# Splitting the row maxima by the upper halves of their words, and holding back fills and first weights

## The chip, the cores and the metric

The kernel runs on one core of one Trainium2 chip. The metric is the device time of one execution in microseconds (us). Three executions of the kernel before were timed; one more was taken with the hardware profiler, and all rows shown here are from it. Engines are named PE (TensorE matmul), PEld (TensorE weight load), DVE (VectorE), ACT (ScalarE), POOL (GpSimd) and SP (SyncE, which only issues DMAs here).

## The reference

B = 32 sequences of S = 128 rows with D = 128 columns go through one cross-attention with 16 heads of 8 columns, and then through a mixture of 8 experts of which each row takes two.

```python
x = x + xattn(layernorm(x), ctx, ctx, Wq, bq, Wk, bk, Wv, bv, Wo, bo)
#   scores = einsum(Qh, Kh) / sqrt(8); attn = softmax(scores); ctx = attn @ Vh; out = ctx @ Wo + bo
x = x + ffn(layernorm(x), w_g, c_fc, c_proj)
#   logits = xf @ w_g.T; top 2 of 8; softmax over the two; rank of each row in its expert by a cumulative sum
#   capacity = 1.25 * N * 2 / 8 = 1280 rows per expert, N = 4096
#   h = relu(buf @ c_fc) ** 2; expert_out = h @ c_proj; gathered, weighted, summed
```

## The kernel before, in words

The kernel has three stages. First, some 50 us of loads and projections. Then the attention, written as steps j = -2 .. 35 by hand: in step j TensorE computes, in this order and interleaved, the scores of block j + 2 for their maxima (scores_for_max, four parts of four heads, bank 0 and 1 in turn), the scores of block j for the exponential (scores_for_exp, four parts), the products with V (times_v) of block j, and the later work of blocks j - 1, j - 2 and j - 3 (context, output projection, normalised rows, router logits). Four blocks are a group; in steps 4r - 2 to 4r + 1 the projections of group r + 2 are put in, one part in each step (u = 0: turn_ctx and half of project_k; u = 1: the other half and project_v; u = 2: turn_x, project_q; u = 3: first_q, rest_q, third_k). Each engine has its own list of instructions per step; they meet by semaphores. Last come the experts: a loop of 256-row chunks, and a combination of the two results of every row.

Q and K are split into three bf16 terms whose products are summed in one bf16 matmul with 48 rows of contraction. They are stored to DRAM as stacks (store_k, store_q) and loaded again in pairs of blocks (load_pair: 384 KB for qs, 384 KB for ks), since the layout changes.

The softmax subtracts each row's maximum. DVE reduces every part of the scores (maxes, L890) to mxt; for block j + 1 it then makes three bf16 parts of the negated maxima in four steps (negative_max: L956, L959, L963, L966); TensorE transposes them (maxima_turned, L1269), ACT copies them to nT (L709), and scores_for_exp adds them through a matmul with pick, a matrix of ones and zeros (L1230). In DVE's list part 0 stands ahead of maxes(ahead, 0), part 1 behind it, then residual (L932), and then parts 2 and 3. The semaphore of part 3, n3, is what maxima_turned waits for.

SP issues its DMAs in the order of its list; a wait holds up all that stands behind it. At steps j = 2, 6, .. 30 it issues a fill of 512 KB of zeros into result_d (L408). From j = 2 to 26, load_pair in the same step, ahead of the fill, waits until s2 is 4j, which is when the scores for the exponential of all blocks before j are computed. At j = 28 and later there is no pair left. Behind the steps it issues load_first(0) and load_second(0, 0), the first expert's weights w1 and w2, 256 KB each (L417, L420).

POOL turns variances to deviations for each step (L580, L583), and scatters normalised rows by indirect DMAs (scatter_unit, L594) when a unit of blocks has been counted. Behind the last of them SP loads rows for the first expert.

Of the kernel before, what the change touches and what calls it, by code (L numbers as in the profile page):

```python
# [35 lines left out]
P = 128  # L36
# [26 lines left out]
def xattn_moe_kernel(nc, x, ctx, Wq, bq, Wk, bk, Wv, bv, Wo, bo, w_g, c_fc, c_proj, out):  # L63
# [39 lines left out]
    with ExitStack() as es:  # L103
# [51 lines left out]
        va = [sb(f"va{i}", [P, H, VW]) for i in range(2)]  # L155
        mxt = [sb(f"mxt{i}", [P, H]) for i in range(2)]
        nrem = sb("nrem", [P, H])
        nparts_pad = sb("nparts_pad", [P, P], BF16)
        nparts = nparts_pad[:, 0:3 * H].rearrange("p (t h) -> p t h", t=3)
        nT = [sb(f"nT{i}", [KC, S], BF16) for i in range(4)]  # L160
# [49 lines left out]
        def part_of_room2(n):  # L210
# [14 lines left out]
            xbo xT_ps cT_ps xT_out cT_out q_ps k_ps v_ps q1 k1 qr_done kr_done q2 k2 q3 k3 v_out q_put k_put  # L225
            s1 mx n1 nr n2 n3 nT_ps nT_out nT_clear pick_made s2 ex av va_in av_out nat rec cn_done cnT_ps cnT_out wo_ps
            x1_done st_done mv_done vare_done rstd_done xs_done xsT_ps xsT_out lg top_done
# [82 lines left out]
        def _(sp):  # L310
# [84 lines left out]
            def step(j):  # L395
                g, u, before_g = projecting(j)
                if j.base % 2 == 0 and j.base >= 0:
                    load_pair(j.base // 2 + 2)
                fill(STEP_FILLS)
                if u == 0 and before_g is not None:  # L400
                    store_q(before_g)
                if u == 1 and g is not None and g.base < NG - 1:
                    load_ctx(g + 1)
                if u == 3 and g is not None:
                    store_k(g)
                if j.base % G == 2 and 0 <= j.base < B:

                    sp.dma_start(res_parts[j.base // G],  # L408
                                 zeros[:].rearrange("p b w -> p (b w)").unsqueeze(1)
                                 .to_broadcast([P, TOP_K * N // P // 4 // NG, 4 * D])).then_inc(s["rfills"], 16)  # L410
# [8 lines left out]
            def load_second(e, i):  # L419
                sp.dma_start(w2[i][:].rearrange("p (n c) -> p n c", n=NF),  # L420
                             c_proj[bass.ds(e, 1)].rearrange("o (n f) c -> (o f) n c", n=NF)
                             ).then_inc(s["w2_in"], 16)

            load_first(0)
            load_second(0, 0)
# [46 lines left out]
        def _(pool):  # L472
# [63 lines left out]
            for part in range(3):  # L536
                pool.wait_ge(s["pick_made"], part)
                pool.affine_select(out=pick[:], in_=pick[:], compare_op=ALU.not_equal, fill=1.0, base=-H * part,
                                   pattern=[[-1, H], [0, S]], channel_multiplier=1).then_inc(s["pick_made"], 1)
# [264 lines left out]
        def _(dve):  # L804
# [78 lines left out]
            def maxes(b, c):  # L883
                if not live(b):
                    return
                dve.wait_ge(s["s1"], b.times(4, c + 1))
                if c == 0:

                    need(dve, s["nr"], b.times(1, -1))
                dve.tensor_reduce(mxt[b.base % 2][:, HC * c:HC * c + HC],  # L890
                                  bank[c % 2][:].rearrange("p (h k) -> p h k", h=HC), AX.X, ALU.max
                                  ).then_inc(s["mx"], 1)
# [55 lines left out]

            def negative_max(b, part):

                if not live(b):
                    return
                if part == 0:
                    need(dve, s["nT_ps"], b.times(1))
                    dve.wait_ge(s["mx"], b.times(4, 4))
                    dve.tensor_scalar(nparts[:, 0, :], mxt[b.base % 2][:], -1.0, None, ALU.mult).then_inc(s["n1"], 1)  # L956
                if part == 1:
                    dve.wait_ge(s["n1"], b.times(1, 1))
                    dve.scalar_tensor_tensor(out=nrem[:], in0=mxt[b.base % 2][:], scalar=-1.0, in1=nparts[:, 0, :],  # L959
                                             op0=ALU.mult, op1=ALU.subtract).then_inc(s["nr"], 1)  # L960
                if part == 2:
                    dve.wait_ge(s["nr"], b.times(1, 1))
                    dve.tensor_copy(nparts[:, 1, :], nrem[:]).then_inc(s["n2"], 1)  # L963
                if part == 3:
                    dve.wait_ge(s["n2"], b.times(1, 1))
                    dve.tensor_tensor(nparts[:, 2, :], nrem[:], nparts[:, 1, :], ALU.subtract).then_inc(s["n3"], 1)  # L966

# [50 lines left out]
            def step(j):  # L1018
                g, u, before_g = projecting(j)
                q = counted(j)  # L1020
                ahead, last, second, third = j + 2, j + (-1), j + (-2), j + (-3)
                negative_max(j + 1, 0)
                maxes(ahead, 0)
                negative_max(j + 1, 1)
                residual(second)
                negative_max(j + 1, 2)
                negative_max(j + 1, 3)
                residual_statistics(second)
# [115 lines left out]
        def _(pe):  # L1144
# [119 lines left out]
            def maxima_turned(b):  # L1264
                pe.wait_ge(s["n3"], b.times(1, 1))
                if b.base < 4:
                    need(pe, s["nT_out"], b.base)
                need(pe, s["xsT_out"], b.times(1, -3))
                pe.transpose(bank[7][:, 0:S // 2].bitcast(BF16), nparts_pad[:], identb[:]).then_inc(s["nT_ps"], 1)  # L1269

# [150 lines left out]
```

## Time and profile before

| what | value |
|---|---|
| three timed runs, median (lowest, highest) | 458.93 us (456.27, 460.6) |
| the profiled execution's own time | 460.69 us |
| span of that execution in the trace | 458.9 us |
| busy: PE, PEld, DVE, ACT, POOL | 80%, 70%, 65%, 49%, 53% of the span |
| HBM read, written | 31.50 MB, 39.26 MB |

Busy shares are averages over three stages with different limits. Matmuls of TensorE overlap, and their ends are modelled, so PE looks nearly always busy in the attention; its waits are easier to read from PEld. In a timeline a bracket gives the idle time of that engine ahead of the instruction, and what ended it; "issue" stands where the profile shows nothing that was waited for.

### The profile page before, as it was taken

Reading aid. Unit: us, or ns where it says so; the run is one execution under the profiler, and the core shown is the slowest. Engines: PE = TensorE matmul, PEld = TensorE weight load, DVE = VectorE, ACT = ScalarE, POOL = GpSimd, SP = SyncE. Lnnn points to the kernel's source line nnn. Section 1 sums busy time; section 2 is a strip of 40 time slices with the busy share of each in tenths; the row PEclk is TensorE's granted clock in tenths of the full one; section 3 lists DMA queues with packets and bytes.
Section 4 is the critical chain, followed back from the end, with each engine's and each line's share of the span. In section 5 each row is a group of like instructions: output and inputs, shape, how many; then the busy total and the mean of one; then the engine's idle time right before and its main releaser. Section 6 shows DMA issues by size and latency. Waiting matters only on the chain.

```text
span 458.9 us, 12476 instructions
## 1 busy us (share of the span) xinstructions
PE 368.4 (80%) x4283; PEld 321.1 (70%) x4283; DVE 300.5 (65%) x920; ACT 222.9 (49%) x508; POOL 241.2 (53%) x351
## 2 busy tenths in 40 slices
PE   2444699999999999999979851499999999999700
PEld 1332487778777777777868640499999999999700
DVE  6742668798888989878867443155555555555547
ACT  2112156565656556465645430265565565565344
POOL 2835513242285675747474777146566566566600
PEclk9999999999999999999999775599999999999955
DMA  5979978999587986759690111523342342341078
GB/s 140 349 232 171 304 232 191 271 244 279 122 204 146 204 168 111 185 131 204 105 214 25 43 38 47 140 83 89 102 126 76 88 127 86 96 126 46 28 271 279
DMA packets 80260, 70.27 MB, mean 153 GB/s; under 512 B 6365, under 2 KB 68071, under 8 KB 80208
## 3 DMA queue, kind: packets, MB, share of 16 engines
q1 hardware_dynamic: 75600, 61.20, 54.1%
q0 software_dynamic: 4608, 8.40, 5.8%
q8 instruction: 30, 0.49, 0.5%
q14 instruction: 22, 0.18, 0.1%
HBM read 31.50 MB, written 39.26 MB: 154 GB/s over the span
## 4 chain that ended last, share of the span: by engine, by line
PE 34%; issue 30%; POOL 22%; DVE 7%; DMA 3%; ACT 1%; SPq 1%; POOLq 1%; DVEq 0%; ACTq 0%
PE bank L1392 15%; POOL slots_d L594 12%; PE bank L1356 4%; PE bank L1357 4%; PE bank L1358 4%; PE bank L1366 2%; DVE xr L1135 2%; POOL vare L580 2%; POOL kp L511 1%; POOL rstd L583 1%; DVE xnA L833 1%; POOL rstdA L497 1%; POOL va L572 1%; POOL qp L516 1%; PE bank L1173 1%
## 5 line engine op out<-in xcount | busy, mean ns | idle before, releaser
L643 POOL DMA_INDIRECT result_d<-rows x80 | 78.5, 981 | 55.5 <-issue 55.2
L890 DVE TENSOR_REDUCE mxt<-bank 128x4 f32<-128x512 f32 x128 | 87.1, 682 | 23.2 <-PE bank L1215 21.4
L699 ACT ACTIVATE pr<-bank 128x512 f32<-128x512 f32 x128 | 75.2, 596 | 42.7 <-PE bank L1230 42.2
L1392 PE MATMUL bank<-w,v_all 128*128 128x128 f32 x640 | 77.6, 275 | 0.0
L1392 PEld LDWEIGHTS bank<-w,v_all 128*128 128x128 f32 x640 | 74.7, 192 | 0.0
L594 POOL DMA_INDIRECT slots_d<-rows,slot x64 | 65.0, 1016 | 17.1 <-issue 16.8
L1229 PE MATMUL bank<-qs,ks 96*128 96x128 bf16 x512 | 70.7, 224 | 2.5 <-issue 2.5
L1230 PE MATMUL bank<-nT,pick 96*128 96x128 bf16 x512 | 70.6, 223 | 0.0
L1101 DVE SCALAR_TENSOR_TENSOR v_all<-bank,v_all 128x512 f32<-128x512 f32 x80 | 54.6, 691 | 22.1 <-ACT v_all L780 20.9
L780 ACT ACTIVATE v_all<-bank 128x512 f32<-128x512 f32 x80 | 47.8, 598 | 17.4 <-PE bank L1358 13.1
L1229 PEld LDWEIGHTS bank<-qs,ks 96*128 96x128 bf16 x512 | 54.9, 108 | 0.2 <-ACT pr L699 0.2
L1215 PE MATMUL bank<-ks,qs 96*128 96x128 bf16 x512 | 51.7, 228 | 3.9 <-DVE mxt L890 2.9
L1230 PEld LDWEIGHTS bank<-nT,pick 96*128 96x128 bf16 x512 | 51.3, 100 | 3.2 <-issue 2.6
L1356 PE MATMUL bank<-bTh,w1h 128*128 128x256 f32 x160 | 49.2, 308 | 0.4 <-DVE bTl L1093 0.4
L1093 DVE TENSOR_TENSOR bTl<-bank,bTh 128x256 fp32r<-128x256 f32 x40 | 17.0, 424 | 48.1 <-ACT bTh L774 45.2
L1215 PEld LDWEIGHTS bank<-ks,qs 96*128 96x128 bf16 x512 | 37.3, 102 | 12.2 <-issue 11.0
L1357 PE MATMUL bank<-bTh,w1l 128*128 128x256 f32 x160 | 45.8, 286 | 0.0
L1358 PE MATMUL bank<-bTl,w1h 128*128 128x256 f32 x160 | 45.7, 286 | 0.0
L580 POOL TENSOR_SCALAR vare<-mv 128x1 f32<-128x1 f32 x32 | 7.3, 227 | 72.8 <-DVE mv L947 72.6
L1242 PE MATMUL bank<-pr,va 128*32 128x128 f32 x1024 | 43.8, 286 | 0.3 <-ACT pr L699 0.2
L788 ACT COPY rows<-bank 128x256 f32<-128x256 f32 x40 | 14.9, 372 | 44.1 <-PE bank L1392 44.1
L1242 PEld LDWEIGHTS bank<-pr,va 128*32 128x32 f32 x1024 | 24.0, 111 | 13.6 <-ACT pr L699 7.8
(135 smaller groups left out, 686.5 us busy)
## 6 DMA issues: line engine op xcount, KB each, us to landing
slots_d<-empty SPq DMA_DIRECT2D x40, 264.0 KB, 7.0
qs<-q_stack_d SPq DMA_DIRECT2D x16, 384.0 KB, 5.9
ks<-k_stack_d SPq DMA_DIRECT2D x16, 384.0 KB, 7.9
rows<-slots_d SPq DMA_DIRECT2D x40, 132.0 KB, 2.8
result_d<-zeros SPq DMA_DIRECT2D x8, 512.0 KB
k_stack_d<-kp SPq DMA_DIRECT2D x8, 384.0 KB, 8.1
q_stack_d<-qp SPq DMA_DIRECT2D x8, 384.0 KB
w<-in_L_ffn_c_fc SPq DMA_DIRECT2D x9, 256.0 KB
```

The lines of the kernel that those rows point to most:

```text
L594: pool.indirect_dma_start(slots_d, bass.IndirectOffsetOnAxis(ap=slot[:, b, k:k + 1], axis=0), rows[:, b, :], None, bounds_check=E * 2 * N ...
L643: pool.indirect_dma_start(result_d, bass.IndirectOffsetOnAxis(ap=br[v % (2 * NCH)][:, t, D:D + 1].bitcast(I32), axis=0), ys[v % NCH][:, t, ...
L699: act.activation(pr[c][:], bank[2 + c % 2][:], ACT.Exp, scale=SCALE).then_inc(s["ex"], 1)
L890: dve.tensor_reduce(mxt[b.base % 2][:, HC * c:HC * c + HC], bank[c % 2][:].rearrange("p (h k) -> p h k", h=HC), AX.X, ALU.max).then_inc(s[ ...
L1215: mm = pe.matmul(bank[c % 2][:, h * S:(h + 1) * S], q_[:, cols], k_[:, cols], start=True, stop=True)
L1229: pe.matmul(to, k_[:, cols], q_[:, cols], start=True, stop=False)
L1230: mm = pe.matmul(to, pick[:, head, :], nT[b.base % 4][:], start=False, stop=True)
L1242: mm = pe.matmul(bank[4][VW * h:VW * (h + 1), to:to + S], wide[:, at:at + VW], pr[c][:, h * S:(h + 1) * S], start=c % 2 == 0, stop=c % 2 == 1,
L1356: pe.matmul(out_, wh, bh, start=first, stop=False)
L1357: pe.matmul(out_, wl, bh, start=False, stop=False)
L1358: return pe.matmul(out_, wh, bl, start=False, stop=last_)
L1392: mm = pe.matmul(bank[6 + i][:, t * D:(t + 1) * D], sq[i][:, f * CH + t * P:f * CH + (t + 1) * P], w2[w][:, f * D:(f + 1) * D], start=f == ...
```

## The change

The maxima are written into the first 16 columns of a tile mr of 128x128 f32. What remains after the upper 16 bits of each word (a bf16 number, its low half cut off) is written into columns 16 to 31, and what remains after the upper halves of those into 32 to 47. TensorE then transposes the upper halves of the whole tile, read as bf16 with a step of two elements. The parts are not negated any more; pick holds -1 in place of 1. Two DVE instructions per block take the place of four, both ahead of residual; mr is double-buffered, and maxes(., 0) waits for the transpose of the block before it. On SP, the fill of results at step j waits for s2 of 4j, and the two loads of the first weights wait for s2 of 128, which is after the last scores for the exponential.

```diff
-        mxt = [sb(f"mxt{i}", [P, H]) for i in range(2)]
-        nrem = sb("nrem", [P, H])
-        nparts_pad = sb("nparts_pad", [P, P], BF16)
-        nparts = nparts_pad[:, 0:3 * H].rearrange("p (t h) -> p t h", t=3)
+        mr = [sb(f"mr{i}", [P, P]) for i in range(2)]
+        high = [m[:].bitcast(BF16).rearrange("p (n two) -> p n two", two=2)[:, :, 1] for m in mr]
@@
                 if j.base % G == 2 and 0 <= j.base < B:
 
+                    sp.wait_ge(s["s2"], j.times(4))
                     sp.dma_start(res_parts[j.base // G],
@@
+            sp.wait_ge(s["s2"], 4 * B)
             load_first(0)
             load_second(0, 0)
@@
-                pool.affine_select(out=pick[:], in_=pick[:], compare_op=ALU.not_equal, fill=1.0, base=-H * part,
+                pool.affine_select(out=pick[:], in_=pick[:], compare_op=ALU.not_equal, fill=-1.0, base=-H * part,
@@
                 if c == 0:
-
-                    need(dve, s["nr"], b.times(1, -1))
-                dve.tensor_reduce(mxt[b.base % 2][:, HC * c:HC * c + HC],
+                    need(dve, s["nT_ps"], b.times(1, -1))
+                dve.tensor_reduce(mr[b.base % 2][:, HC * c:HC * c + HC],
@@
-            def negative_max(b, part):
...
+            def first_rest(b):
+
+                if not live(b):
+                    return
+                i = b.base % 2
+                dve.wait_ge(s["mx"], b.times(4, 4))
+                dve.tensor_tensor(mr[i][:, H:2 * H], mr[i][:, 0:H], high[i][:, 0:H], ALU.subtract).then_inc(s["r1"], 1)
+
+            def second_rest(b):
+
+                if not live(b):
+                    return
+                i = b.base % 2
+                dve.wait_ge(s["r1"], b.times(1, 1))
+                dve.tensor_tensor(mr[i][:, 2 * H:3 * H], mr[i][:, H:2 * H], high[i][:, H:2 * H], ALU.subtract
+                                  ).then_inc(s["r2"], 1)
@@
-                negative_max(j + 1, 0)
+                first_rest(j + 1)
                 maxes(ahead, 0)
-                negative_max(j + 1, 1)
+                second_rest(j + 1)
                 residual(second)
-                negative_max(j + 1, 2)
-                negative_max(j + 1, 3)
                 residual_statistics(second)
@@
-                pe.wait_ge(s["n3"], b.times(1, 1))
+                pe.wait_ge(s["r2"], b.times(1, 1))
@@
-                pe.transpose(bank[7][:, 0:S // 2].bitcast(BF16), nparts_pad[:], identb[:]).then_inc(s["nT_ps"], 1)
+                pe.transpose(bank[7][:, 0:S // 2].bitcast(BF16), high[b.base % 2], identb[:]).then_inc(s["nT_ps"], 1)
```

## Rows read from the trace of the kernel before

**Rows 1.** Busy time by stretch: length, PE, PEld, DVE, ACT, POOL, clock, DMA, GB/s.

```profile
175.00:200.00 25.00, 23.83 (x368) 19.44 (x366) 20.99 (x79) 14.46 (x34) 16.53 (x24) 1.00 0.79 168
250.00:275.00 25.00, 19.16 (x237) 14.70 (x234) 12.44 (x61) 10.32 (x25) 18.16 (x25) 0.76 0.13 43
```

**Rows 2.** Waits from 75 to 225 us: total us, times, longest.

```profile
PEld bank L1275 <- DVE rows L972: 4.3, 11, 0.5
...
PEld bank L1288 <- DVE ohg L983: 2.6, 4, 0.8
...
PEld bank L1269 <- DVE nparts_pad L966: 1.4, 4, 0.4
```

**Rows 3.** Timeline of weight loads in one group of steps: start, length, instruction.

```profile
183.32 0.14 PEld L1275 LDWEIGHTS bank<-ident,rows 128*128 128x128 f32 x1 [0.27 <-DVE rows L972]
...
189.99 0.14 PEld L1275 LDWEIGHTS bank<-ident,rows 128*128 128x128 f32 x1 [0.47 <-DVE rows L972]
...
193.74 0.10 PEld L1269 LDWEIGHTS bank<-identb,nparts_pad 128*128 128x128 bf16 x1 [0.40 <-DVE nparts_pad L966]
...
204.02 0.10 PEld L1288 LDWEIGHTS bank<-ohg,before 128*128 128x128 bf16 x1 [0.41 <-DVE ohg L983]
```

**Rows 4.** Timeline of DVE in one step, behind the residual.

```profile
199.94 0.17 DVE L963 CAST nparts_pad<-nrem 128x16 bf16<-128x16 f32 x1
200.15 0.18 DVE L966 TENSOR_TENSOR nparts_pad<-nrem,nparts_pad 128x16 bf16<-128x16 f32 x1
200.24 0.29 DVE L940 BATCH_NORM_STATS2 st<-xr 128x6 f32<-128x128 f32 x1
```

**Rows 5.** Two of the four instructions: shortest, median, longest ns.

```profile
L956 DVE TENSOR_SCALAR nparts_pad<-mxt x32: 164/175/1027, 51.7 to 255.4; 128x16 bf16<-128x16 f32 x32
...
L966 DVE TENSOR_TENSOR nparts_pad<-nrem,nparts_pad x32: 174/175/177, 53.6 to 256.6; 128x16 bf16<-128x16 f32 x32
```

**Rows 6.** Timeline at the first block, DVE and weight loads.

```profile
51.66 1.03 DVE L956 TENSOR_SCALAR nparts_pad<-mxt 128x16 bf16<-128x16 f32 x1
...
53.84 0.10 PEld L1269 LDWEIGHTS bank<-identb,nparts_pad 128*128 128x128 bf16 x1 [1.30 <-DVE nparts_pad L966]
```

**Rows 7.** Timeline of SP behind the last pair of blocks.

```profile
227.93 1.31 SPq L408 DMA_DIRECT2D result_d<-zeros  x2
229.28 1.03 SPq L417 DMA_DIRECT2D w<-in_L_ffn_c_fc  x1
```

**Rows 8.** Timeline of TensorE, first instructions of steps 26 to 28 and one pause.

```profile
227.67 0.23 PEld L1215 LDWEIGHTS bank<-ks,qs 96*128 96x128 bf16 x4 [0.20 <-issue]
...
233.34 0.23 PEld L1215 LDWEIGHTS bank<-ks,qs 96*128 96x128 bf16 x4 [0.20 <-issue]
...
238.83 0.22 PE L1229 MATMUL bank<-qs,ks 96*128 96x128 bf16 x1 [2.51 <-issue]
...
243.09 0.23 PEld L1215 LDWEIGHTS bank<-ks,qs 96*128 96x128 bf16 x4 [0.20 <-issue]
```

**Rows 9.** Busy time by stretch around two bursts of transfers, columns as above.

```profile
183.00:188.00 5.00, 4.88 (x69) 3.90 (x65) 4.12 (x16) 2.77 (x8) 3.92 (x6) 1.00 0.98 308
...
233.00:238.00 5.00, 3.29 (x45) 2.70 (x46) 4.30 (x19) 1.89 (x5) 3.59 (x6) 1.00 1.04 332
...
240.00:242.00 2.00, 2.00 (x25) 1.67 (x18) 0.00 (x0) 0.63 (x2) 0.98 (x1) 0.50 0.27 81
```

**Rows 10.** Timeline of POOL, first instructions of steps 28 and 31.

```profile
245.77 0.23 POOL L580 TENSOR_SCALAR vare<-mv 128x1 f32<-128x1 f32 x1 [4.74 <-DVE mv L947]
...
264.72 0.22 POOL L580 TENSOR_SCALAR vare<-mv 128x1 f32<-128x1 f32 x1 [2.67 <-DVE mv L947]
```

**Rows 11.** Timeline of ACT, first use of the first weights.

```profile
282.76 0.60 ACT L766 CAST w1h<-w 128x512 fp32r<-128x512 f32 x1
```

**Rows 12.** Transposes, grouped by line: count, busy us, mean ns, idle before.

```profile
L1256 PE MATMUL bank<-ident,cn 128*128 128x128 f32 x32 | 10.9, 342 | 0.9 <-DVE cn L908 0.9
...
L1269 PE MATMUL bank<-identb,nparts_pad 128*128 128x128 bf16 x32 | 7.5, 234 | 2.0 <-DVE nparts_pad L966 1.9
```

More of the change, by code:

```diff
@@ L225, in xattn_moe_kernel @@
             xbo xT_ps cT_ps xT_out cT_out q_ps k_ps v_ps q1 k1 qr_done kr_done q2 k2 q3 k3 v_out q_put k_put
-            s1 mx n1 nr n2 n3 nT_ps nT_out nT_clear pick_made s2 ex av va_in av_out nat rec cn_done cnT_ps cnT_out wo_ps
+            s1 mx r1 r2 nT_ps nT_out nT_clear pick_made s2 ex av va_in av_out nat rec cn_done cnT_ps cnT_out wo_ps
             x1_done st_done mv_done vare_done rstd_done xs_done xsT_ps xsT_out lg top_done
@@ L947, in residual_moments @@
                 dve.bn_aggr(mv[:], st[:]).then_inc(s["mv_done"], 1)
-            def negative_max(b, part):
+            def first_rest(b):
                 if not live(b):
                     return
[L953 to L966, printed above, removed]
+                i = b.base % 2
[8 more added lines that the diff above has]
+                                  ).then_inc(s["r2"], 1)
             def normed(b):
```

## The prediction

> **What bounds the kernel now.** I read the busy time by stretch first. From 50 to some 250 us, the attention, PE is busy nearly throughout and DVE for some 84% [rows 1]: neither has much to spare, and the question is which one waits for the other. Then I read the waits, on the weight loads, since matmuls overlap and hide their own pauses. In the attention TensorE waits for DVE in three places above all, at the normalised rows, the counting matmul and the transposed maxima [rows 2]: together 8.3 us in 150 us, which is 5.5 groups of steps (a group's four steps repeat about every 27 us), so 1.5 us a group. The timeline of one group gives them one by one: 0.27, 0.47, 0.40 and 0.41 us, in its steps u = 0, 1, 2 and 3 [rows 3]. Between them TensorE's order sets the time. Third, I looked for pauses that are none of these. There is one large one: in step 27 TensorE stops in the middle of a part whose only wait stands at its head, for 2.51 us, with nothing that the profile shows to wait for. The step lasts 243.09 - 233.34 = 9.75 us where the one before it, with the same work, lasts 233.34 - 227.67 = 5.67 us [rows 8]: 4.1 us are lost. Part of it is the pause itself; the rest is clock, since the granted clock is down to 0.50 (1.2 GHz) from 240 to 242 us, behind the pause [rows 9]. Last, the chain of what ended last runs over POOL's scatters, then the expert loop, which the change does not touch. In steps 31 to 35 POOL works nearly without a gap, so what counts is when it can begin there, at 264.72 us, behind the mean of that step from DVE [rows 10], which hangs on TensorE. Until then POOL has idle time ahead of it (4.74 and 2.67 us) and sets nothing for long; so time that the attention loses or wins ahead of step 31 reaches the end.
>
> **Two DVE instructions less per block.** Gone are the cast L963 and the subtraction L966; L956 and L959 are replaced by two subtractions of 128x16. Behind the residual L963 starts at 199.94 and the statistics at 200.24 [rows 4], so the two take 0.30 us of DVE's time in each step. For the two that stay I take the 0.175 us of L966, an instruction of the same kind and size, whose 32 lie between 174 and 177 ns, while L956 lies between 164 and 1027 ns [rows 5]. The bounds for the saving: 0.30 us, or the full length of both, 0.17 + 0.18 = 0.35 us [rows 4]. The reading of every second half-word as bf16 by these two is in no row; between free and twice the 0.175 us it could take 0.35 us back, but 16 elements are too few for a stream to matter against an instruction's fixed length, which 128x16 and 128x4 inputs share here, so I take nothing.
>
> Where it lands: in every step DVE waits at maxes(., 0) for TensorE, so savings do not add up over steps, but each step's saving stands ahead of its own wait at the rows or the count. In step u = 2 the wait is at the transpose itself. There the new order counts: the second subtraction follows directly on maxes(., 0), ahead of the residual, and so the parts are there some 0.7 us earlier than now, more than the 0.40 us waited; all of it goes. The others shrink by the smaller of wait and saving: u = 0 0.27, u = 1 0.30, u = 3 0.30. Sum 1.27 us a group, for five groups (steps 2 to 21) 6.35 us. What is late next is mostly ACT's exponentials ahead of times_v; were they to take the whole place of u = 0, 1 and 3, 0.40 x 5 = 2.0 us would be left. With 0.35 us saved it is 0.27 + 0.35 + 0.40 + 0.35 = 1.37 a group, 6.9 us.
>
> **The first block.** L956 takes 1.03 us there, beside POOL's work, and TensorE waits 1.30 us at the transpose [rows 6]. Without the long instruction and the two behind it the parts are there about 1.2 us earlier: 0.86 from L956 being 0.17, and 0.30 for L963 and L966. TensorE has nothing in between. I take 1.2 us; the bounds are 0.4 (the new subtraction is as slow there as L956) and 1.3. In steps 22 to 29 and 30, 31 the waits for DVE are small or POOL's; I take nothing.
>
> **The added wait at maxes(., 0).** It asks for the transpose of the block before, which stands in TensorE's list ahead of the scores that the same instruction waits for anyway. It costs nothing at any speed of the engines. The transpose no longer has to be over before part 0: nothing waited there.
>
> **The strided transpose.** TensorE reads 128 columns as bf16 with a step of two. No row has such a read. The nearest rows are the transpose of the packed tile, 234 ns, and that of a 4-byte tile, 342 ns [rows 12]; the bytes spanned are those of the second. Bounds 0 and 0.11 us x 32 = 3.5 us; a gain is excluded, since it reads no fewer columns. I take 0, as the element type and the count are those of the first. The Trainium skill, page "SBUF — State Buffer", section "Door 1: The DMA port swizzle", says that a step costs nothing while two accesses fall in one 16-byte line, up to 8 elements of bf16; no run so far shows it, and by it the cost would be 0.
>
> **Fills and first weights.** For the fills at j = 2 to 26 the new wait has the value that load_pair, ahead of it in the same step, already waited for: nothing changes there. Only the last fill (step 30) and the two weights change. Now they go out right behind the last pair and the fill of step 26, from 227.93 us on [rows 7]: 768 KB of pairs, 1 MB of fills and 512 KB of weights at once, and the DMA engines are full until about 238 us, with 332 GB/s at the end; the pause of TensorE lies in the tail of that burst. Earlier groups have a burst of 308 GB/s and no pause [rows 9], but less is queued there. My reading: TensorE's next instructions come by DMA, and that fetch stands behind the backlog. With the change the backlog is 768 + 512 KB, 1 MB less, over some 3 us earlier at the rate of the rows. So the pause and the lowered clock behind it go: 4.1 us. POOL's idle 4.74 us ahead of step 28 [rows 10] shows that it can follow: 0.6 us remain. Bounds: 0 (pause stays), 4.1. Who waits behind SP's new waits: behind the fill of step 30 only the weights, behind the weights the loads of expert rows, which come at 290 us. The weights now go out at some 262 us instead of 229 and take some 3 us; they are used at 282.76 [rows 11], less the time gained: some 6 us of cover at least. If that cover were gone, each us late would be a us at the end.
> The rule that speaks against this is in the Trainium skill, page "Runtime: NRT & Kernel Launch", section "Instruction fetch mechanics": crossing a block of instructions costs one bump of a queue and is mostly hidden. By it the pause is no fetch, and stays.
>
> **Sum.** The profiled execution took 460.69 us (span 458.9, so 1.8 lie around it): 460.69 - 6.35 - 1.2 - 4.1 = 449.0 us. It is 1.8 us above the median of the three runs; they spread from 456.3 to 460.6, and I leave this in the range, since the pause need not come in all of them.
>
> **The rivals.**
> *The pause is not the burst's.* Then it stays where it is, or moves: 449.0 + 4.1 = 453.1. For it: one event, and the same rate of transfer elsewhere does no harm [rows 9]; it is also what the rule above gives. Against it: nothing else is near, and it stands alone in 200 us. 0.2.
> *TensorE or ACT takes the place of DVE.* The three smaller waits turn into waits for ACT: 460.69 - 2.0 - 4.1 = 454.6. For it: some of ACT's waits stand just behind DVE's. Against: between these waits and times_v TensorE has projections that it does in the meantime. 0.12.
> *Neither part does what it says*: the waits refill and the pause stays: 460.69 - 2.0 = 458.7, no measurable change. 0.07.
> *The strided transpose is slow* (slower). It stands in TensorE's list in each of 32 steps, and its result is waited for by ACT and the logits. It decides from 11.65 / 32 = 0.36 us each, three times the difference between the two rows of transposes; with 0.5 us, about 449.0 + 16 = 465. 0.06.
> The forecast itself has 0.55.
>
> **How the numbers follow.** A measurement of this kernel can tell about 1%, 4.6 us. Faster by more means under 454.3: the forecast, most of the first rival, half of the second, 0.77 together; within 1%: 0.17; slower: 0.06. The range: below, 6.9 + 1.3 + 4.1 with the 1.8 us of the median gives 446.6, and 444 if the second lowered clock (256 to 262 us) goes as well; above, to the second rival with some of the 3.5 us of the transposes, 456.
>
> **What would show it.** In the profile after: no wait of over 0.1 us at L1269 in the attention; waits for the normalised rows and the count down to under 0.2 us each; a group of four steps of 25.8 instead of 27.1 us; two DVE subtractions of about 175 ns; a mean of about 234 ns at the transpose; no pause marked "issue" in TensorE from 225 to 245 us, clock 1.00 there, step 27 at 5.6 us; POOL's step 31 starting 11 to 12 us earlier and the scatters behind it as long as now; the weights landing ahead of their first use. The forecast is wrong if the group's length does not move, or if a new pause stands behind the fill of step 30 or the weights, where the clock could fall again.

## The result: a third of the forecast gain, and the profile after

Twenty runs of each kernel give 459.08 us before (455.92 to 461.25) and 455.52 after (452.42 to 458.98): a ratio of 0.9936, with a 95% interval of [0.9911, 0.9962]. The change makes the kernel some 3 us faster, where 10 to 11.7 were forecast, and 455.5 lies inside the range but 6.5 us above the predicted 449.0. The profiled execution took 455.69 us (span 453.9) against 460.69.

To see where the gain stayed, I measured every step from one row of ACT to the next of the same kind (`avs<-bank`, once a step), in three profiled executions of each kernel (the one shown and two more, below). "Won" is the mean start before less the mean start after, each stretch by itself:

| stretch | won, us | forecast, us |
|---|---|---|
| up to the end of step 1 | 0.90 | 1.2 |
| steps 2 to 21 (five groups), without the odd steps named below | -0.65 | 6.35 |
| steps 22 to 26 | 0.91 | 0 |
| step 27 | 0.96 | 4.1 |
| steps 28 and 29 | 0 | 0 |
| step 30 | 1.42 | 0 |

The means of the three include some longer steps in the five groups (one step of 7.20 us where its like last 6.18, and two smaller ones), so by step 26 they show 0.68 us won and not 1.2; by step 31 it is 3.1 us.

The waits of 75 to 225 us, as in [rows 2]:

```profile
PEld bank L1251 <- DVE cn L907: 4.1, 4, 1.0
...
PEld bank L1270 <- DVE rows L969: 3.1, 10, 0.4
...
PEld bank L1283 <- DVE ohg L980: 1.7, 4, 0.5
...
DVE rden L900 <- PE bank L1246: 0.9, 5, 0.2
```

The transpose of the maxima (1.4 us before) is gone from the list, the rows have 1.2 us less and the count 0.9. But the wait for `cn`, the context that the sums normalise, went from 0.8 to 4.1 us, four waits of 1.0 us. It took nearly all that the others gave. Its line before:

```profile
PEld bank L1256 <- DVE cn L908: 0.8, 4, 0.2
```

The weight loads of one group, as in [rows 3], show it in step u = 0, and what is left in the others:

```profile
182.14 0.14 PEld L1251 LDWEIGHTS bank<-ident,cn 128*128 128x128 f32 x1 [1.01 <-DVE cn L907]
...
183.28 0.14 PEld L1270 LDWEIGHTS bank<-ident,rows 128*128 128x128 f32 x1 [0.31 <-DVE rows L969]
...
189.77 0.14 PEld L1270 LDWEIGHTS bank<-ident,rows 128*128 128x128 f32 x1 [0.29 <-DVE rows L969]
```

One group in steps (10 to 13), before and after: u = 0 6.42 and 7.28 us, u = 1 7.13 and 6.96, u = 2 6.91 and 6.45, u = 3 6.63 and 6.46. Three steps won 0.80 us together, one lost 0.86.

DVE's timeline shows why. First after, then before, from the residual, and before from the mean, to the context:

```profile
178.39 0.28 DVE L931 TENSOR_TENSOR xr<-bank,xr 128x128 f32<-128x128 f32 x1
178.71 0.29 DVE L939 BATCH_NORM_STATS2 st<-xr 128x6 f32<-128x128 f32 x1
...
179.51 0.17 DVE L946 BATCH_NORM_AGGREGATE mv<-st 128x2 f32<-128x6 f32 x1
179.82 0.26 DVE L900 RECIPROCAL rden<-bank 128x16 f32<-128x16 f32 x1
180.00 1.89 DVE L833 TENSOR_SCALAR xnA<-xr,mvA,rstdA 128x128 f32<-128x128 f32 x4
181.81 0.28 DVE L907 TENSOR_TENSOR cn<-bank,rden 128x128 f32<-128x128 f32 x1
```

```profile
180.58 0.17 DVE L947 BATCH_NORM_AGGREGATE mv<-st 128x2 f32<-128x6 f32 x1
180.73 0.26 DVE L901 RECIPROCAL rden<-bank 128x16 f32<-128x16 f32 x1
180.90 1.02 DVE L833 TENSOR_SCALAR xnA<-xr,mvA,rstdA 128x128 f32<-128x128 f32 x4
181.84 0.28 DVE L908 TENSOR_TENSOR cn<-bank,rden 128x128 f32<-128x128 f32 x1
```

The four instructions of norm(g), L833, last 1.89 us instead of 1.02. Nothing in them changed. One of the four takes all of the difference, 1206 ns for some 340; shortest, median and longest, after, then before:

```profile
L833 DVE TENSOR_SCALAR xnA<-xr,mvA,rstdA x4: 254/340/1206, 180.0 to 180.7; 128x128 f32<-128x128 f32 x4
L833 DVE TENSOR_SCALAR xnA<-xr,mvA,rstdA x4: 254/341/341, 180.9 to 181.6; 128x128 f32<-128x128 f32 x4
```

Beside them POOL runs third_q, L516, a two-input operation; after, then before:

```profile
179.77 0.22 POOL L580 TENSOR_SCALAR vare<-mv 128x1 f32<-128x1 f32 x1 [2.38 <-DVE mv L946]
180.08 0.72 POOL L583 TENSOR_TENSOR rstd<-vare,mhalf 128x1 f32<-128x1 f32 x1
180.65 1.15 POOL L516 TENSOR_TENSOR qp<-qr,qp 128x512 bf16<-128x512 f32 x1
```

```profile
181.15 0.81 POOL L583 TENSOR_TENSOR rstd<-vare,mhalf 128x1 f32<-128x1 f32 x1
181.81 1.15 POOL L516 TENSOR_TENSOR qp<-qr,qp 128x512 bf16<-128x512 f32 x1
```

Before, L516 starts at 181.81, as the last of the four comes to its end (180.90 + 1.02 = 181.92). After, it starts at 180.65, inside them; the last of the four starts at 180.68, and ends at 181.89, just behind L516's 181.80. POOL's chain hangs on the mean (L946); norm(g) stands behind rden, which now waits for TensorE (the last of the waits above, five times). From the mean's start on, norm(g) starts 0.32 us later before and 0.49 after, and L516 1.23 and 1.14. A shift of a quarter of a microsecond put the two on top of each other.

The two remaining instructions, over all blocks (shortest, median, longest), as in [rows 5], and the transpose, as in [rows 12]:

```profile
L954 DVE TENSOR_TENSOR mr<-mr x32: 163/174/1037, 51.4 to 251.9; 128x16 f32<-128x16 f32 x32
L962 DVE TENSOR_TENSOR mr<-mr x32: 157/165/629, 53.0 to 252.1; 128x16 f32<-128x16 f32 x32
```

```profile
L1264 PE MATMUL bank<-identb,mr 128*128 128x128 bf16 x32 | 7.2, 225 | 0.4 <-DVE mr L962 0.4
```

The first block, as in [rows 6]; the first subtraction is as long as the L956 that it replaces:

```profile
51.43 1.04 DVE L954 TENSOR_TENSOR mr<-mr 128x16 f32<-128x16 f32 x1
...
53.21 0.10 PEld L1264 LDWEIGHTS bank<-identb,mr 128*128 128x128 bf16 x1 [0.91 <-DVE mr L962]
```

SP behind the last pair, as in [rows 7]. The row of the fills is one for both and lasts 24.10 us, as the second one waits in it for its step; the weights leave at 261:

```profile
226.41 24.10 SPq L407 DMA_DIRECT2D result_d<-zeros  x2
261.64 2.00 SPq L419 DMA_DIRECT2D w<-in_L_ffn_c_proj  x1
```

TensorE in step 27, as in [rows 8], and busy time by stretch, as in [rows 9]:

```profile
231.59 0.23 PEld L1210 LDWEIGHTS bank<-ks,qs 96*128 96x128 bf16 x4 [0.20 <-issue]
...
235.79 0.22 PE L1224 MATMUL bank<-qs,ks 96*128 96x128 bf16 x1 [1.42 <-issue]
...
239.57 0.34 PEld L1210 LDWEIGHTS bank<-ks,qs 96*128 96x128 bf16 x4 [0.38 <-issue]
```

```profile
232.00:234.00 2.00, 2.00 (x31) 1.84 (x31) 1.94 (x7) 1.29 (x5) 1.40 (x2) 1.00 0.83 275
234.00:236.00 2.00, 0.58 (x8) 0.46 (x9) 1.71 (x10) 0.23 (x1) 1.63 (x4) 1.00 0.13 38
...
238.00:240.00 2.00, 2.00 (x29) 1.36 (x26) 1.38 (x6) 0.63 (x3) 0.98 (x1) 0.50 0.21 70
...
257.00:259.00 2.00, 2.00 (x37) 1.68 (x36) 1.43 (x7) 0.88 (x3) 1.33 (x2) 1.00 0.10 34
```

The burst did get smaller: at the pause it is down to 38 GB/s, where 332 flowed in [rows 9]. The pause is there all the same, at the same matmul, 1.42 us long, and the clock falls to 0.50 behind it. In the last row the clock is at 1.00 where the kernel before had a second fall in step 30:

```profile
257.00:259.00 2.00, 1.99 (x17) 1.61 (x15) 0.83 (x5) 1.18 (x3) 1.60 (x4) 0.50 0.18 63
```

POOL begins step 31 5.58 us earlier than in [rows 10], and the weights' first use (277.28 us for [rows 11]'s 282.76) comes 16 us behind the issue that loads them:

```profile
242.29 0.23 POOL L580 TENSOR_SCALAR vare<-mv 128x1 f32<-128x1 f32 x1 [3.23 <-DVE mv L946]
...
259.14 0.22 POOL L580 TENSOR_SCALAR vare<-mv 128x1 f32<-128x1 f32 x1 [0.51 <-DVE mv L946]
```

### The profile page after: what moved, and what is told of

It is laid out like the page before. It is cut to its first block, busy times and chain, and to the rows that moved or that the text cites. A ratio compares the mean times of both kernels' runs of the same rounds, so it can differ in the third digit from the quotient of the medians.

```text
span 453.9 us, 12381 instructions
## 1 busy us (share of the span) xinstructions
PE 361.8 (80%) x4283; PEld 317.2 (70%) x4283; DVE 297.1 (65%) x856; ACT 221.9 (49%) x508; POOL 241.1 (53%) x351
## 4 chain that ended last, share of the span: by engine, by line
PE 34%; issue 27%; POOL 22%; DMA 7%; DVE 5%; SPq 3%; ACT 1%; POOLq 1%; DVEq 0%
PE bank L1387 15%; POOL slots_d L594 12%; PE bank L1351 4%; PE bank L1352 4%; PE bank L1353 4%; DMA rows<-result_d 2%; PE bank L1361 2%; DMA q_stack_d<-qp 2%; POOL kp L511 1%; POOL vare L580 1%; DVE xnA L833 1%; POOL rstdA L497 1%; DMA k_stack_d<-kp 1%; POOL rstd L583 1%; POOL qp L516 1%
## 5 line engine op out<-in xcount | busy, mean ns | idle before, releaser
L889 DVE TENSOR_REDUCE mr<-bank 128x4 f32<-128x512 f32 x128 | 87.2, 683 | 24.1 <-PE bank L1210 22.7
L1224 PE MATMUL bank<-qs,ks 96*128 96x128 bf16 x512 | 69.0, 221 | 1.4 <-issue 1.4
L1225 PE MATMUL bank<-nT,pick 96*128 96x128 bf16 x512 | 68.9, 220 | 0.0
L1224 PEld LDWEIGHTS bank<-qs,ks 96*128 96x128 bf16 x512 | 53.9, 106 | 0.2 <-ACT pr L699 0.2
```

The lines of the kernel that those rows point to most:

```text
L889: dve.tensor_reduce(mr[b.base % 2][:, HC * c:HC * c + HC], bank[c % 2][:].rearrange("p (h k) -> p h k", h=HC), AX.X, ALU.max).then_inc(s[" ...
L1224: pe.matmul(to, k_[:, cols], q_[:, cols], start=True, stop=False)
L1225: mm = pe.matmul(to, pick[:, head, :], nT[b.base % 4][:], start=False, stop=True)
```

## The experiments

Three questions were open: which of the two parts gives the time, whether L516 is what lengthens norm(g), and what the pause of step 27 hangs on. The table has all of what was measured; a ratio is to the kernel before on the same chip. "Steps 2 to 21" is the length of the five groups, read as above, and the last four columns are from the one profiled execution.

| kernel | runs, median us | ratio and 95% interval | norm(g) us | steps 2 to 21 | pause, step 27 | step 30 |
|---|---|---|---|---|---|---|
| before | 20, 459.08 | 1 | 1.02 | 134.22 | 2.51, 9.76 | 7.59 |
| before_look2 | 1, 458.39 | | 1.02 | 134.19 | 2.51, 10.42 | 5.41 |
| before_look3 | 1, 459.38 | | 1.02 | 134.23 | 2.24, 9.53 | 7.53 |
| after | 20, 455.52 | 0.9936 [0.9911, 0.9962] | 1.89 | 134.87 | 1.42, 7.98 | 5.42 |
| after_look2 | 1, 456.23 | | 1.89 | 135.26 | 2.51, 9.44 | 5.43 |
| after_look3 | 1, 457.49 | | 1.89 | 135.93 | 1.69, 9.40 | 5.41 |
| m_only | 12, 456.73 | 0.998 [0.9936, 1.0024] | 1.89 | 134.92 | 1.97, 8.79 | 5.42 |
| f_only | 12, 457.79 | 1.0017 [0.9979, 1.0055] | 1.03 | 134.22 | 1.42, 8.69 | 7.79 |
| norm_first | 6, 450.04 | 0.9877 [0.9818, 0.9937] | 1.09 | 130.93 | 1.69, 8.41 | 5.40 |
| thirdq_behind_v | 12, 451.57 | 0.991 [0.9878, 0.9941] | 1.03 | 132.05 | 1.14, 7.78 | 5.41 |
| before_norm_late | 6, 462.33 | 1.0102 [1.0053, 1.0151] | 1.95 | 139.75 | none, 5.65 | 5.41 |
| norm_first_m | 10, 452.98 | 0.9916 [0.9883, 0.9949] | 1.09 | 130.86 | 1.96, 8.62 | 5.41 |
| fills_last | 6, 450.89 | 0.9877 [0.9824, 0.9929] | 1.09 | 130.91 | 0.2, 5.64 | 6.10 |
| burst_more | 6, 452.11 | 0.9839 [0.9786, 0.9893] | 1.09 | 131.66 | 2.79, 10.51 | 5.42 |
| rest_in_gap | 6, 451.76 | 0.9844 [0.9809, 0.988] | 1.08 | 131.38 | 1.69, 7.29 | 5.42 |

**Each part alone.** m_only is the kernel after without SP's two new waits; f_only is the kernel before with them.

```diff
-                    sp.wait_ge(s["s2"], j.times(4))
@@
-            sp.wait_ge(s["s2"], 4 * B)
```

> The maxima part alone, with the two new waits on SP left out. Theory (a collision takes the gain): in each group of four steps the step u = 0 is some 0.85 us longer than before (7.28 instead of 6.43 us), because one of the four instructions of norm(g) waits for POOL's two-input subtraction L516, and the other three are some 0.8 us shorter together; so a group stays at 27.1 us, and against before only some 1.1 us of the first block and 0.15 us in each of steps 22 to 26 are won: 1.5 to 2.5 us, ratio 0.995 to 0.997, with the pause of 2.5 us in step 27 as before. Rival (the fills and weights lengthen u = 0): the group falls to 25.8 us and the ratio to about 0.985.

> The two waits on SP alone, with the maxima as before. Both theories of the groups: 27.1 us a group, norm(g) 1.03 us. Theory of the fetch (the pause in step 27 is a fetch of instructions that stands behind the queue of transfers): it stays at the same instruction and is shorter, some 1.5 us instead of 2.5 us, step 27 about 8 us instead of 9.75; with the clock in step 30 as it may fall, 1.8 to 4 us won, ratio 0.991 to 0.996. Rival (the pause has nothing to do with the transfers): 2.5 us as before, ratio 0.998 to 1.002.

Neither moved the time by what can be told: by the lower ends of their intervals the waits alone gain no more than 0.2% (1 us), and the maxima alone 0.6% at most. For f_only the 0.991 to 0.996 expected is excluded. So which part gives how much of the 3 us isn't shown by the times. In the profile the two separate cleanly. norm(g) of 1.89 us and the short step 30 belong to the maxima; the shorter pause goes with the waits in these two profiles, and step 27 is alike in both.

**norm(g) out of L516's way.** norm_first puts it ahead of the sums, where DVE has nothing to wait for; thirdq_behind_v leaves DVE alone and puts POOL's L516 behind one copy, L572.

```diff
                 residual_moments(second)
-                sums(last)
                 if u == 0 and g is not None:
                     norm(g)
+                sums(last)
```

> The changed kernel with norm(g) moved ahead of sums(last) on DVE, so that it need not wait for TensorE's transpose and begins some 0.3 us earlier. Collision theory: norm(g) takes 1.03 us again, the wait of TensorE for the normalised context in u = 0 falls from 1.0 us to under 0.3, a group takes about 26.2 us instead of 27.15; 5 groups give 4 to 5 us against the changed kernel, ratio to before about 0.983. Rival (TensorE or ACT sets the group anyway): norm(g) is short, but a group stays near 27 us and the ratio at 0.993.

```diff
                 deviation(j + (-2))
+                v_beside_ones(j + 1)
                 if u == 0 and before_g is not None:
                     third_q(before_g)
-                v_beside_ones(j + 1)
```

> The changed kernel with POOL's subtraction third_q (L516) moved behind v_beside_ones, some 0.46 us later; DVE's order is as in the changed kernel. Collision theory: it begins about 1.4 us after the mean instead of 0.97, behind the last issue of norm(g) at 1.1, so norm(g) takes 1.03 us and a group about 26.2 us, as with norm(g) moved; ratio to before about 0.984. Rival (norm(g) is long for a reason of DVE's own, such as where it starts against TensorE): it stays at 1.89 us and a group at 27.1.

Both bring norm(g) back to 1.03 to 1.09 us, from either engine's side. DVE and POOL in norm_first:

```profile
175.25 0.17 DVE L946 BATCH_NORM_AGGREGATE mv<-st 128x2 f32<-128x6 f32 x1
175.34 1.09 DVE L833 TENSOR_SCALAR xnA<-xr,mvA,rstdA 128x128 f32<-128x128 f32 x4
```

```profile
176.37 1.15 POOL L516 TENSOR_TENSOR qp<-qr,qp 128x512 bf16<-128x512 f32 x1
```

In norm_first the five groups last 130.93 us, 3.3 less than before and 3.9 less than after; the wait for `cn` is 0.20 again. Steps 10 to 13 last 6.45, 6.97, 6.45 and 6.47. The timed gain over the kernel after is not resolved: the intervals of norm_first (0.9877) and of after (0.9936) overlap, and neither kernel came down to the expected 0.983 and 0.984. In thirdq_behind_v L833 runs from 177.50 to 178.53 and L516 starts at 178.39, with the last of the four already under way, and that is enough. Its one group of 27.39 us among others of 25.75 to 26.57 makes up its longer sum.

**The collision put into the kernel before.** If L516 is the cause and not the new maxima, moving norm(g) later must bring 1.9 us into a kernel that has the old ones.

```diff
                 sums(last)
+                normal_context(last)
                 if u == 0 and g is not None:
                     norm(g)
-                normal_context(last)
```

> The kernel before, with norm(g) moved behind normal_context(last) on DVE, some 0.3 to 0.8 us later in the step, and nothing else. Collision theory: one of its four instructions now meets POOL's two-input subtraction in this kernel too, so norm(g) takes 1.5 to 1.9 us instead of 1.03. What waits behind it is no more the normalised context but the maxima and the normalised rows, so some 0.5 us a group, 2 to 4 us in all, are lost; ratio to before 1.004 to 1.009. Rival (the long norm(g) belongs to the new maxima, for instance to where mr lies): norm(g) stays at 1.03 us and the ratio at 1.000.

It does, in all five groups, and costs 1.0% [0.5, 1.5]; how much of that is the held instruction and how much the later place of norm(g) isn't separated. Here `cn` is ahead of norm(g), so the wait for it is not what pays; the rest of the step is late. DVE and POOL:

```profile
184.33 0.29 DVE L908 TENSOR_TENSOR cn<-bank,rden 128x128 f32<-128x128 f32 x1
184.53 1.95 DVE L833 TENSOR_SCALAR xnA<-xr,mvA,rstdA 128x128 f32<-128x128 f32 x4
```

```profile
184.92 1.22 POOL L516 TENSOR_TENSOR qp<-qr,qp 128x512 bf16<-128x512 f32 x1
```

Here it is the third of the four that is held. It starts at 185.04, 0.12 us behind L516, lasts 1187 ns and ends 0.09 us behind L516's 186.14; the fourth follows with its usual 334 ns.

```profile
L833 DVE TENSOR_SCALAR xnA<-xr,mvA,rstdA x4: 334/340/1187, 184.5 to 186.2; 128x128 f32<-128x128 f32 x4
```

**The pause: less in the queue, and more.** fills_last and burst_more build on norm_first. The first issues the fills of steps 26 and 30 behind the first weights, so that only the pair is in flight at step 27; the second issues the fills of steps 18, 22, 26 and 30 all at step 26. norm_first_m is norm_first without SP's waits.

```diff
-                if j.base % G == 2 and 0 <= j.base < B:
...
+                if j.base % G == 2 and 0 <= j.base < B - G - 2:
+                    fill_result(j.base // G)
@@
             load_first(0)
             load_second(0, 0)
+            fill_result(NG - 2)
+            fill_result(NG - 1)
```

> The changed kernel with norm(g) first on DVE, and with the fills of steps 26 and 30 issued behind the first weights, after the attention. So only the last pair (768 KB) is in flight around step 26. Theory of the fetch behind the backlog: no pause in step 27, which takes 5.44 us instead of 8.4, the clock stays at 1.00, and some 3 us are won against the same kernel with the fill of step 26 in place; ratio to before about 0.981. Rival (the pause comes at that instruction whatever is queued): a pause of 1.1 to 1.7 us in step 27, ratio as with norm(g) first alone, 0.988.

```diff
-                if j.base % G == 2 and 0 <= j.base < B:
...
+                if j.base % G == 2 and 0 <= j.base < B - 3 * G - 2:
+                    fill_result(j.base // G)
+                if j.base == B - G - 2:
+                    for i in range(NG - 4, NG):
+                        fill_result(i)
```

> As the one before, but with the fills of steps 18, 22, 26 and 30 all issued at step 26, behind the last pair: 2 MB of fills behind 768 KB. Theory of the backlog: the transfers end some 4 us later than with one fill, about step 27's end, and the pause in step 27 grows to 4 to 6 us, step 27 to 11 to 13 us; ratio to before about 0.997. Rival (the pause does not go with the queued amount): 1.1 to 1.7 us as with one fill, ratio 0.988.

> The changed kernel with norm(g) first on DVE, without the two new waits on SP. It tells what the waits are worth where the collision is gone. Groups as in the kernel with norm(g) first, 26.2 us on the mean. Theory that the waits shorten the pause: 2.0 to 2.5 us of pause in step 27 instead of 1.1 to 1.7, 1 us lost, ratio to before about 0.990. Rival (they are worth nothing): ratio as with them, 0.988.

The pause is 0.2 us without a fill (one profile), 1.14 to 2.51 with one, 1.96 to 2.51 in all but one of the profiles with two fills and the weights, and 2.79 with four fills (one profile). The ranges overlap, before_norm_late has the whole burst and no pause, and 2.79 is far from the 4 to 6 us expected of burst_more: the amount queued alone does not set the pause. Nor does the time follow the pause; fills_last was expected at 0.981 and burst_more at 0.997. fills_last, with next to none, has norm_first's ratio, 0.9877; burst_more, with the longest, has the smallest of the four (the intervals of all four overlap). In fills_last the clock falls somewhere else, behind 2 us in which TensorE works for 0.86:

```profile
230.00:234.00 4.00, 4.00 (x76) 3.26 (x76) 3.33 (x16) 2.00 (x5) 3.21 (x5) 1.00 0.11 35
...
242.00:244.00 2.00, 0.86 (x13) 0.67 (x12) 0.11 (x1) 0.86 (x2) 1.90 (x4) 1.00 0.22 72
...
244.00:249.00 5.00, 4.25 (x41) 3.46 (x42) 2.40 (x11) 1.78 (x5) 4.12 (x7) 0.66 0.13 44
```

Its step 27 wins 2.8 us on norm_first's and step 28 0.4, and steps 29 and 30 give 1.4 back (7.56 + 6.10 for 6.85 + 5.40); the rest, 1.7 us in this one profile, is less than the intervals can tell.

**What TensorE waits for in the pause.** The traces tell it. One DMA queue carries nothing but instructions, 30 packets in the execution, 0.49 MB, so 16 KB each; in the attention one comes for every 256 of TensorE's instructions, as the trace lists them. The page of the profile before counts them, and below it stands the same queue from 236.3 to 237.4 us, where the pause begins:

```profile
q8 instruction: 30, 0.49, 0.5%
...
q8 instruction: 1, 0.02, 5.9%
```

That packet starts at 236.35 and lands at 237.39; TensorE goes on at 238.83. So it is everywhere. Of 345 places, 256 instructions apart, in the 15 profiles, TensorE loses over 0.5 us at 20, the 13 pauses of step 27 and seven others (steps 5, 9, 12 and 23), and in all 20 it goes on 1.2 to 1.5 us behind the landing of the packet. Where the packet had landed 1.9 us ahead or more, TensorE's starts were never over 0.22 us apart. The pause is a wait for instructions. The packet for the place before, in step 26, starts when TensorE has done 81 to 112 of the 256 instructions ahead of it; for the pause of step 27 it starts after 226 to 256 of them (at 233.35 us in the kernel after), in fills_last after 181, and in before_norm_late, whose burst is the whole one, after 76. Why it got through there is not shown.

**How much the profiles scatter.** One profile shows one execution, and step 27 differs between them, so each kernel was profiled twice more, unchanged.

> The kernel before once more, one look, to see whether the pause in step 27 comes in every execution. Theory A (it comes whenever the burst is there): 2 to 2.6 us of pause and 9 to 9.8 us for step 27. Theory B (it comes in some executions, which is why the two waits on SP moved the median by nothing): absent or under 1 us in one of the two looks, with step 27 at 5.7 us and the whole some 4 us shorter.

> A second look at the kernel before; the same two theories and numbers.

> The changed kernel once more, one look. Theory A: a pause of 1.1 to 1.7 us in step 27, which takes about 8 us. Theory B: as long as that, or absent with step 27 at 5.45 us. In both, norm(g) takes 1.89 us and a group 27.1 us, since these do not vary.

> A second look at the changed kernel; the same two theories and numbers.

With two fills and the weights queued (before three times, m_only, norm_first_m, before_norm_late) the pause is 2.51, 2.51, 2.24, 1.97, 1.96 and none: a mean of 1.87, step 27 8.80 us. With SP's waits (after three times, f_only, norm_first, thirdq_behind_v, rest_in_gap) it is 1.42, 2.51, 1.69, 1.42, 1.69, 1.14 and 1.69: a mean of 1.65, step 27 8.43. The difference, 0.2 us of pause and 0.4 of step, of 4.1 forecast, is smaller than the scatter within each set (1.14 to 2.51 us with the waits). Step 30 has another pattern: with the old maxima 7.59, 5.41, 7.53, 7.79 and 5.41, with the new ones never over 5.43, but for fills_last.

**Where the removed 0.30 us went.** Each step won some 0.17 us. In the timeline after, above, the statistics start 0.32 us behind the residual, where [rows 4]'s L940 stood 0.50 behind the residual (L932, at 199.74). The residual of [rows 4]'s step:

```profile
199.74 0.28 DVE L932 TENSOR_TENSOR xr<-bank,xr 128x128 f32<-128x128 f32 x1
```

Perhaps only 0.18 of the 0.30 was to be had, since the statistics read what the residual writes. If so, the second subtraction can be done for nothing in that gap.

```diff
                 maxes(ahead, 0)
-                second_rest(j + 1)
                 residual(second)
+                second_rest(j + 1)
```

> The kernel with norm(g) first on DVE, with second_rest moved behind residual, so that it stands between residual and its statistics. Theory (the statistics wait for the residual's result, 0.32 us from start to start, whatever stands between, so that of the 0.30 us of the two removed instructions only 0.17 were won): second_rest fits in that wait, the statistics start 0.32 us after the residual as before the move, and each step u = 1 and u = 3 and each of steps 23 to 26 that waits for DVE is up to 0.09 us shorter; a group some 0.2 us shorter, 26.0 us on the mean, in all about 1 us, ratio to before 0.985 to 0.988. Rival (DVE's instructions there are not bound by that wait): the statistics start 0.40 us after the residual and no step changes.

```profile
181.92 0.28 DVE L931 TENSOR_TENSOR xr<-bank,xr 128x128 f32<-128x128 f32 x1
182.12 0.16 DVE L962 TENSOR_TENSOR mr<-mr 128x16 f32<-128x16 f32 x1
182.23 0.29 DVE L939 BATCH_NORM_STATS2 st<-xr 128x6 f32<-128x128 f32 x1
```

From residual to statistics it is 0.31 us with the subtraction inside, 0.32 without: it is free. Steps of kind u = 0 last mostly 6.35 us for 6.45, those of kind u = 3 6.36 to 6.41 for 6.44 to 6.47, and a group 0.2 us less; those of kind u = 1, expected to be shorter too, are as long as before (6.92 to 6.99 us for 6.92 to 7.01). Two steps are longer by 1.4 us than norm_first's (step 12 7.87 us and step 23 6.84, with pauses for instructions of 1.23 and 1.42 us); the first is why the sum in the table is no smaller. The interval of its ratio, 0.9844, overlaps norm_first's, so the time does not show the gain.

## Why the prediction was wrong

**Two DVE instructions less per block: the size was wrong, and one step of the reasoning failed.** The term was 6.35 us; the five groups came out 0.65 us longer. Two errors add up. The smaller is the price: 0.30 us was read from 199.94 to 200.24 as what the two instructions occupy. That stretch was partly one that DVE would have waited through anyway, between a residual and the statistics that read it. The term should have been 0.18 a step; the measured 0.17 (u = 1 and u = 3) agrees, and so do the 0.14 to 0.24 in steps 22 to 26, where I had forecast nothing. In norm_first, where the collision is gone, the five groups won 3.3 us, about half of the forecast; the kernel before with norm(g) moved in the same way was not run, so what the move alone gives is not known. The larger error is the sentence "each step's saving stands ahead of its own wait". It holds in three steps of four. In u = 0 DVE, being ahead, waits for TensorE at rden, and POOL's L516, which hangs on the earlier mean, runs into norm(g): 0.80 to 0.86 us lost in each group, 4.2 us in five. I had asked what the faster engine would wait for, and not what an engine it feeds would start at a new moment. norm_first, thirdq_behind_v and before_norm_late show the mechanism from three sides. Even without the collision u = 0 wins nothing (6.42 and 6.45 us in norm_first): DVE waits there at rden for TensorE's context, five times in the waits, and what it has saved is spent.

**Step u = 2 was right**: 0.46 us for 0.40, and the wait at the transpose is gone.

**The first block: 0.81 for 1.2.** The transpose comes 0.39 us earlier, counted from the block's first scores (2.30 for 2.69 us), because the first subtraction takes 1.04 us there as L956 took 1.03. This was the bound of 0.4 that I had named and not taken; what is long there is not the kind of instruction but what POOL does beside it. In both kernels POOL runs a two-input addition of 128x512, L505, from 0.26 us ahead of this instruction (after 51.17 to 52.44, before 51.40 to 52.66), and the instruction ends 0.03 us behind it. By these times it is the collision of norm(g) once more, and it stood in the profile before; no run moves L505 to test it. Step 1 is another 0.42 us shorter.

**The added wait at maxes(., 0)** cost nothing: no such wait stands in the list.

**The strided reads were right**: the transpose takes 225 ns, against the 234 of the packed tile, and the two subtractions 174 and 165 ns, against the 175 assumed (no row of the kernel before has the inputs of 128x4 that the prediction leans on there; the smallest are 128x6 and 128x8). The statement of the Trainium skill, page "SBUF — State Buffer", section "Door 1: The DMA port swizzle", that a step costs nothing while the accesses share a line, agrees with this one step, of two elements, read by TensorE.

**Fills and first weights: the step that failed is "so the pause and the lowered clock behind it go".** The pause stays in seven of seven profiles with SP's waits, and the clock falls to 0.50 at it in six of them (in rest_in_gap it stays at 1.00 and step 27 lasts 7.29 us). The change takes the fill of step 30 and the weights out of the burst, 1 MB of 2.25, and leaves the pair and the fill of step 26; a pause of 1.65 us on average remains of 1.87. The reading of the pause as a fetch of instructions was right, as the packets show; that the fetch stands behind the backlog fits 13 of the 14 profiles with a fill queued, and not before_norm_late. What was wrong is that with a backlog of 1.25 MB the packet would be there in time: this was never set against the moment at which TensorE needs the packet, and with it the packet still starts only at 233.35 us, 3.0 us earlier than before, when TensorE had done 237 of the 256 instructions ahead of the place. I also took one event of one profile for a constant of the kernel: before_norm_late, with the whole burst, has no pause at all. And the price of the clock was taken as if it belonged to this pause alone: fills_last has next to no pause, and a fall of the clock later, at 244 us. The rule of the Trainium skill that spoke against, page "Runtime: NRT & Kernel Launch", section "Instruction fetch mechanics", says that crossing a block of instructions is mostly hidden. The traces agree with "mostly" (325 of 345 places cost less than 0.5 us); that the pause of step 27 is for this reason no fetch, as I had drawn from it, is refuted.

**Step 30 was no part of the sum**, only of the lower end of the range. It gave the most in the three pairs of profiles, 1.42 us on average: 2.1 to 2.4 us in executions in which the clock used to fall. Why the new maxima avoid it isn't settled: f_only keeps the fall, m_only doesn't have it, and before_norm_late hasn't either, with the old maxima.

**The weights** were no cost, as said: 16 us lie between their issue and their use.

That 455.5 lies inside the range is partly luck: 0.91 us of steps 22 to 26 and 1.42 of step 30 stood at nothing in the sum and made up for some of what the groups and the pause withheld. Of the rivals, the one in which neither part does what it says (the waits refill and the pause stays, 458.7) is nearest to what happened, though it had 0.07; the waits refilled behind DVE itself and not behind TensorE or ACT. "The pause is not the burst's" (453.1) has the pause staying, but not for its reason. The bound I took for DVE's saving should have reached down to a loss, since POOL works beside DVE in every step.

## What to carry to other kernels

Before shortening an engine's queue, list for each step what it feeds and on which engine that then runs at the same time as what: an instruction that nobody touched can become twice as long. Price a removed instruction by what the next one that matters can start earlier, not by its slot: behind a producer the slot may be idle time anyway. Take a single long pause from several profiles before putting all of it in a sum, and where it carries no wait, look for the last packet of the instruction queue ahead of it. Moving one call (norm_first) won 3.9 us in the five groups of the profile against the kernel after, more than the whole change gave.

## What the runs showed of the hardware

A DVE operation on 128x128 f32 with scalars, SBUF to SBUF, that starts 0.03 to 0.12 us behind the start of a two-input operation of POOL of 1.15 to 1.22 us lasts 1187 to 1206 ns for some 340; four in a row take 1.02 to 1.09 us alone and 1.89 to 1.95 beside it. The Trainium skill, page "SBUF — State Buffer", section "Who interferes with whom", says that of a DVE operation in a two-port mode and one of GpSimd the first to start holds the shared ports for its whole length and the other is blocked; the trace agrees (the held one ends 0.09 us behind POOL's in both kernels shown), though it does not show the mode. Before, it was DVE that came first, and norm(g) showed nothing of it.

In the timelines shown, a residual of 128x128 and the statistics that read it start 0.31 to 0.32 us apart on DVE, with or without a 128x16 subtraction between them.

TensorE's instructions come in packets of 16 KB, one for every 256 of them in the attention. At the 20 of 345 places where TensorE stood still for over 0.5 us it went on 1.2 to 1.5 us behind a packet's landing; in step 27 the pause was 1.14 to 2.79 us in 13 of 15 profiles, in the one of the kernel before while 339 GB/s went over the DMA engines (236 to 238 us). At 12 of these 13 pauses the granted clock fell to 0.50, in the kernel after from 1.00 at 234 to 236 us to 0.50 at 238 to 240; at that of rest_in_gap (1.69 us) it stayed at 1.00.
